# Moving a layer norm's root between ScalarE's copies, and an int8 layer's additions behind the attention's maximum

### Which function is being tuned?

```python
xn = layernorm(x)                                  # x: 8 x 2048 x 4096 f32, eps 1e-5
q, k, v = xn @ Wq.T + bq, xn @ Wk.T + bk, xn @ Wv.T + bv     # 32 query heads, 16 kv heads, of 128
w = softmax(where(causal, q @ k.T / sqrt(32), -inf))         # head h uses kv head h % 16
attn = w @ v
xs = max(abs(xn), axis=-1) / 127
xi = clip(round(xn / xs), -128, 127)
y = ((xi @ w_int8.T) * matmul_out_scale).astype(float16)     # w_int8: 4096 x 4096
out = x + attn + y * weight_scale * xs.astype(float16)
```

### What was edited?

Layer norm: from tile 5 on ScalarE takes the root of the next tile between the second and the third of its four copies of this tile, where it took it after the fourth. VectorE's reciprocal and the product behind it move out of `stats` and behind the eviction of the tile five back. Int8 slots: `add_ffn` is split. The scaling out of PSUM stays where it was, at the slot's start; the additions go to the end of the slot's first half, behind the eviction, maximum and row sum of the first item.

```diff
--- before.py
+++ after.py
@@ -765,8 +765,10 @@
                 norm_piece(tt, 0)
                 norm_piece(tt, 2)
                 for bg in range(4):
+                    if bg == 2 and 5 <= tt < NT - 1:
+                        sqrt_var(tt + 1)
                     evac_x(tt, bg)
-                if tt + 1 < NT:
+                if tt < 5:
                     sqrt_var(tt + 1)
             act.wait_ge(np_done, 2 * NT)
             for n in range(N_ITEMS):
@@ -790,6 +792,8 @@
                 v.wait_ge(mv_done, tt + 1)
                 v.tensor_scalar(nmean[:, tt:tt + 1], mv[:, 2 * tt:2 * tt + 1], -1.0, None,
                                 ALU.mult).then_inc(nm_done, 1)
+
+            def norm_scalars(tt):
                 v.wait_ge(std_done, tt + 1)
                 v.reciprocal(rstd[:, tt:tt + 1], std[:, tt:tt + 1]).then_inc(rc0_done, 1)
                 v.wait_ge(nm_done, tt + 1)
@@ -876,16 +880,18 @@
                 v.wait_ge(h16_done, t + 1)
                 v.tensor_copy(xs_all[:, t:t + 1], xs16[:, 0:1])
 
-            def add_ffn(f):
-                nb, tt = FFN_ORDER[f]
-                b = FFN_BUF[nb]
-                xs_, as_ = xst[f % 2], ast[f % 2]
+            def scale_ffn(f):
                 v.wait_ge(pj_done, FFN0 + f + 1)
                 if f == 0:
                     v.wait_ge(pv_done, 480)
                 if f >= 1:
                     v.wait_ge(f_done, f)
                 v.tensor_scalar(y16[:], pj_ps[f % 2][:], mos_sb[:, 0:1], None, ALU.mult).then_inc(y_done, 1)
+
+            def add_ffn(f):
+                nb, tt = FFN_ORDER[f]
+                b = FFN_BUF[nb]
+                xs_, as_ = xst[f % 2], ast[f % 2]
                 v.wait_ge(st_sem(st_ld, f), 32 * nth(f))
                 v.tensor_tensor(xs_[:], xs_[:], as_[:], ALU.add).then_inc(xa_done, 1)
                 if f == 0 or FFN_ORDER[f - 1][0] != nb:
@@ -908,6 +914,7 @@
                     v.wait_ge(const_ld, 32)
                 if tt >= 5:
                     evac_tile(tt - 5)
+                norm_scalars(tt)
             for tt in range(NT - 5, NT):
                 evac_tile(tt)
             v.wait_ge(na_done, 2 * NT)
@@ -919,7 +926,7 @@
                         if S - 1 < FFN0:
                             evac_slot(S - 1)
                         else:
-                            add_ffn(S - 1 - FFN0)
+                            scale_ffn(S - 1 - FFN0)
                     if 0 <= h - 3 < N_ITEMS:
                         evac_o(h - 3)
                     if h < N_ITEMS:
@@ -928,6 +935,8 @@
                         row_sum(h - 2)
                     for t, c in q_at(Q_NORM, h - 1):
                         absmax(t, c)
+                    if hh == 0 and S >= FFN0 + 1:
+                        add_ffn(S - 1 - FFN0)
 
     return nc
```

### What did one profiled run look like?

How to read it: one execution, slowest core, us unless ns; L and a number is a source line. 1 busy time by engine, 2 the same in 40 slices (tenths; PEclk the granted TensorE clock), 3 DMA queues, 4 the chain that set the end, 5 groups by cost and what they waited for, 6 DMA issues and landing times.

```text
span 3361.9 us, 72571 instructions; the slowest of 8 cores (3329.6 to 3361.9 us)
## 1 busy us (share of the span) xinstructions
PE 3223.3 (96%) x25728; PEld 1912.6 (57%) x25728; DVE 1778.0 (53%) x3459; ACT 818.2 (24%) x1650; POOL 592.3 (18%) x859
## 2 busy tenths in 40 slices
PE   4899999999999999999999999999979999999999
PEld 4876656565665656566565765656534444444444
DVE  4556655555555655555556555555555444444433
ACT  3543233323233333332332333323221000000000
POOL 2212122212222222212222211002222111100100
PEclk8999999999999999999999999999989999999999
DMA  9558889989998989999998988779987555535543
GB/s 241 168 110 136 149 151 147 148 127 145 151 145 138 151 150 147 139 148 145 146 144 137 152 141 126 110 114 169 213 168 173 180 169 167 166 117 169 166 116 107
DMA packets 867967, 502.95 MB, mean 150 GB/s; under 512 B 675488, under 2 KB 743072, under 8 KB 867616
## 3 DMA queue, kind: packets, MB, share of 16 engines
q1 hardware_dynamic: 792640, 333.12, 51.7%
q0 software_dynamic: 74976, 165.19, 26.1%
HBM read 305.16 MB, written 83.89 MB: 116 GB/s over the span
## 4 chain that ended last, share of the span: by engine, by line
PE 79%; DMA 10%; DVE 4%; issue 3%; SPq 2%; ACT 1%; POOL 1%; DVEq 0%; ACTq 0%; POOLq 0%
PE pj_ps L607 29%; PE pj_ps L612 23%; PE pj_ps L603 11%; DMA pt_big<-p_big 6%; PE o_ps L656 6%; PE s_ps L635 6%; DVE ngm L835 2%; DMA out<-xst 2%; SPq L346 1%; PE o_ps L572 1%; DMA W<-wqkv 1%; PE pj_ps L572 1%; DMA ast<-s_at 1%; ACT xT L726 1%; PE tr_ps L556 1%
## 5 line engine op out<-in xcount | busy, mean ns | idle before, releaser
L607 PE MATMUL pj_ps<-xT,W 128*128 128x512 bf16 x5760 | 1305.4, 380 | 0.0
L607 PEld LDWEIGHTS pj_ps<-xT,W 128*128 128x128 bf16 x5760 | 560.7, 98 | 642.0 <-issue 5.8
L835 DVE TENSOR_REDUCE ngm<-s_ps 128x1 f32<-128x128 f32 (+15 forms) x512 | 661.2, 1291 | 55.0 <-DVE s_ps L833 3.1
L859 DVE SCALAR_TENSOR_TENSOR at_st<-o_ps,rcp,bvt 128x128 f32<-128x128 f32 x512 | 179.0, 350 | 579.7 <-PE o_ps L656 568.8
L742 ACT ACTIVATE p_big<-s_ps,ngm 128x1024 bf16<-128x1024 f32 (+7 forms) x256 | 189.7, 741 | 1127.8 <-DVE ngm L835 1075.4
L612 PE MATMUL pj_ps<-xT 128*128 128x512 bf16 x2048 | 456.7, 384 | 0.0
L603 PEld LDWEIGHTS pj_ps<-W,xT 128*128 128x128 bf16 x7680 | 437.5, 98 | 19.6
L603 PE MATMUL pj_ps<-W,xT 128*128 128x128 bf16 x7680 | 448.4, 219 | 0.0
L612 PEld LDWEIGHTS pj_ps<-xT 128*128 128x128 bf16 x2048 | 202.2, 99 | 244.2 <-issue 11.7
L888 DVE TENSOR_SCALAR y<-pj_ps,mos_sb 128x512 f16<-128x512 f32 x128 | 96.0, 750 | 423.4 <-PE pj_ps L612 422.5
L635 PE MATMUL s_ps<-kT,qT 128*128 128x512 bf16 (+3 forms) x1200 | 301.0, 348 | 10.9 <-ACT p_big L742 10.5
(11 more groups left out here) (71 smaller groups left out, 2064.4 us busy)
## 6 DMA issues: line engine op xcount, KB each, us to landing
W<-wqkv POOLq DMA_DIRECT2D x256, 256.0 KB, 5.2
x_pc<-x SPq DMA_DIRECT2D x64, 512.0 KB, 8.5
s_at<-at_st SPq DMA_DIRECT2D x512, 64.0 KB, 4.0
xp<-x POOLq DMA_DIRECT2D x128, 256.0 KB, 4.0
xT<-wf POOLq DMA_DIRECT2D x128, 256.0 KB, 5.1
xst<-x SPq DMA_DIRECT2D x110, 256.0 KB, 3.4
ast<-s_at SPq DMA_DIRECT2D x110, 256.0 KB, 4.2
out<-xst SPq DMA_DIRECT2D x110, 256.0 KB, 2.5
```

The lines of the kernel that those rows point to most:

```text
L607: ins = pe.matmul(ps[:], W[:, w, k, :], xT[:, 4 * tc:4 * tc + 4, k, :], start=(k == 0), stop=(k == NK - 1))
L835: v.reduce_max(ngm[:, n % 4:n % 4 + 1], s_ps[:, base:base + nl], AXX, negate=True).then_inc(mx_done, 1)
L859: v.scalar_tensor_tensor(at_st[n % 3][:], o_ps[n % 2][:, 0:128], rcp[:, n % 4:n % 4 + 1], bvt[g % 2][:], ALU.mult, ALU.add).then_inc(o_don ...
```

### How long did it take before?

| | us |
|---|---|
| time, median of 3 runs | 3371.66 |
| lowest, highest | 3367.28, 3593.01 |
| the profiled execution's own time | 3363.46 |
| its span (slowest core; the others 3329.6 to 3347.3) | 3361.9 |
| PE busy | 3223.3 (96%) |
| DVE busy | 1778.0 (53%) |
| ACT busy | 818.2 (24%) |

### Did it help?

New time over old: 0.9899, so faster.

The changed kernel took 3324.11, 3333.78 and 3341.7 us, the kernel before 3359.56 to 3375.47 us in the same comparison: a ratio of 0.9899, 95% interval 0.986 to 0.9938.

The account below looks back on a forecast made before the run. The prediction took TensorE to bound the kernel nearly everywhere, so savings in its waits count in full: 17 + 17 + 7 = 41 us. Predicted: 3330 us, with 3310 to 3356 holding it 8 times in 10.

Parts of the forecast that it names:

- int8 terms: Int8 slots sharing TensorE with attention: 17 us from the wait for the exponential, about 7 us from fewer slow matmuls.
- Step 1: Layer norm stretch: eviction no longer behind the root, root two copies earlier; 17 of TensorE's 18.8 us wait saved.
- Step 2: Int8 slots with attention: first item's maximum ahead of the additions saves 17 of 24.2 us waiting for the exponential.
- Step 3: Matmuls after long waits: 16 took 4.99 us instead of 3.62; some six such waits fewer give about 7 us.
- Step 4: Int8 slots: late strips delay every second maximum and next scaling, about 3385 us; slower by over 2% given 0.02.

### Why the total was right and its int8 terms were not

The kernel became 1.0% faster (ratio 0.9899, 0.986 to 0.9938; 3324 to 3342 us) mainly because in the layer norm stretch TensorE no longer waits for the eviction of a projection tile: that wait fell from 18.8 us to nothing on the median core, and the stretch from 213.5 to 195.3 us. With this part of the change alone the kernel took 0.9941 (0.9922 to 0.9961) of the time before. The two intervals overlap, so what the int8 part adds is read from its own stretch, from the first scaling of an int8 slot to the last value product of attention: 172.8 us, and 177 to 181 us in the four kernels that keep the old order and the full transfers.

Step 1, that taking the eviction out from behind the root is worth 17 us of an 18.8 us wait: right, 16 to 20 us were measured in the four kernels that have this part whole. The prediction took both ends of the change to count. Each was enough: with only VectorE's eviction moved ahead of the reciprocal the stretch took 196.2 us, with only the root taken earlier 197.4 us. Before, VectorE waited 4.0 us a tile for the root ahead of the eviction; with the root alone taken earlier it waited 2.0 us. Those 2.0 us cover the 1.7 us a tile that TensorE had waited, and an eviction moved ahead of the root doesn't have the wait before it at all.

Step 2, that the attention's maximum ahead of the int8 additions frees 17 us of a 24 us wait for the exponential: the mechanism was right, the size was not. This is the step that failed. The wait for the exponential went from 25.2 us to 0.0 on the median core, but the wait for the transposed exponentials rose from 4.1 to 22.8 us, and the stretch became only 4 to 8 us shorter. The prediction saw that something would return and named the wrong thing: late strips holding up the second item's maximum. With the additions moved behind that second maximum as well, VectorE waited for no strip and the stretch was no shorter (176.2 us against 172.8). What returned is the transfers. While the int8 weights and rows of the next block are loaded, a transpose landed up to 15.4 us after its issue. It had done so before (up to 16.0 us), but then TensorE stood still for the exponential at that time: its longest wait, 6.4 us, ended 1.2 us before such a transpose landed. With those 32 loads cut to an eighth of their data, the worst landing was 7.9 us, the new wait vanished (at most 1.4 us on any core) and the changed kernel's stretch fell from 172.8 to 143.3 us. Under the same cut the kernel before took 164.9 us, so the reordering is worth 21.6 us where the transfers leave room, and 4 to 8 us as the kernel stands.

The Trainium skill, DMA: Bandwidth & Descriptors, section "Issuing engines are not separate DMA queues", says that DMAs started by the scalar, sync or gpsimd engine "will ultimately run on the same 16 DMA engines and interleave with each other". The traces agree: transposes issued by SyncE landed sooner when only GpSimd's loads were made lighter, the worst first-half transpose of each core after 5.6 to 7.9 us instead of 11.2 to 15.4. What the runs don't tell is whether the packets wait in the queues or at the memory behind them.

Step 3, that six long waits fewer give 7 us by the clock (six times 1.4 us make 8): failed with step 2. The new waits are as long as the old ones (up to 6.9 us on the slowest core against 6.4). On each kernel's slowest core five groups of 16 matmuls took longer than their usual 3.62 us, by 8.5 us together before and 8.4 us after, so the clock gave nothing back. The granted clock of the stretch stayed at 0.93 on the median core; with the lighter transfers it was 1.00 in the changed kernel and 0.97 in the kernel before.

Step 4, the price of a bad outcome, that strips hold up every second maximum: it did not happen. By its own terms that case comes to 3379 us (3371.66, 24 more, 17 less), or 3386 with the 7 us of the clock on top, where the prediction wrote 3385.

The sum was 41 us. The stages hold 18.2 + 8.1 us of gain and 24 us in the median core's span (medians of parts need not add up); the slowest core's time fell by 33.5 us (3367.28 to 3333.78, medians). That the predicted 3330 us came so close is luck: the int8 terms were some 16 us too large (17 + 7 predicted, 8 measured), and the time of the slowest core fell by more than the median core's. In the profile of the kernel before its slowest core spent 20 us more than its neighbours in the projections, which the change leaves alone; in a later comparison the kernel before took 3347 to 3354 us. Each of the seven other kernels profiled for this has a core that took 2171.0 to 2180.2 us there, against 2163 to 2170 on their median cores, and not always the same core. That this lag is chance is argued from this, not shown by a run.

### What carries over to other kernels?

A wait in the profile names only the last of several limits. Before its whole length is booked as gain, look for what else was due to end at the same moment. In the int8 slots with attention the kernel before already had transposes that landed 11 to 16 us after their issue, output stores that took up to 10 to 14 us and, on the slowest core, strips that VectorE waited up to 6.7 us for, which was the sign that the next limit lay close. The DMA share of that stretch alone was not: 0.84 to 0.88 of 16 engines before, and 0.80 to 0.86 in the changed kernel with lighter transfers, where the limit was gone. Where two orderings each take an instruction out from behind a late producer, one of them is enough; compare the wait (1.7 us a tile) with how much earlier each would let the instruction run (4.0 us and 2.0 us) before doing both. And when a prediction is checked, cut the span at events that every core shows: the total alone would have hidden that the int8 terms were three times too large or more.

### What did the runs show of the hardware?

A transpose of 128 x 1024 elements between two places in SBUF that takes 3.0 us to land at best took up to 16.0 us in the kernel before and up to 15.4 us in the changed one in the stretch in which GpSimd's queue was loading 256 KB pieces; the last eight on the slowest core before, behind those loads, took 3.1 to 4.1 us. With 32 of those loads cut to an eighth of their data the worst was 7.3 us in the kernel before and 7.9 us in the changed one.

After a wait of 4.5 to 9.4 us TensorE ran the next 16 matmuls in 4.2 to 6.3 us instead of 3.62, on any core of either kernel and whichever it had waited for, the exponential or its transpose. Such a wait therefore costs 0.6 to 2.6 us more than its row says, and these come back only if the wait itself goes, not if it changes its name: all slow groups of the int8 slots with attention together lost 8.5 us on the slowest core before, 8.4 us after the change, and 1.7 us in the changed kernel with the lighter transfers.
